# Head of 226 edge rows instead of 210 in a fused GNN and mixture-of-experts kernel, with a new plan of its node tiles

**Trace summary.** How to read it: one execution, slowest core, us unless ns; L and a number is a source line. 1 busy time by engine, 2 the same in 40 slices (tenths; PEclk the granted TensorE clock), 3 DMA queues, 4 the chain that set the end, 5 groups by cost and what they waited for, 6 DMA issues and landing times. The chain is left out here.

```text
span 1652.9 us, 39989 instructions
## 1 busy us (share of the span) xinstructions
PE 1356.5 (82%) x14228; PEld 1166.1 (71%) x14228; DVE 1096.6 (66%) x3967; ACT 707.5 (43%) x1538; POOL 1029.2 (62%) x948
## 2 busy tenths in 40 slices
PE   1168999989999989988888989777465599999991
PEld 1146778877887777877777878666464599999991
DVE  7866765768677676778788888875335455555550
ACT  6323343433445444443333332222122467766760
POOL 2177767667767677766767777677752255555552
PEclk8559999999999999998988899678676799999996
DMA  9666434444444445444444444434841355555556
GB/s 303 172 219 200 128 95 120 126 131 140 135 125 121 125 134 145 144 127 132 137 121 132 145 125 120 112 113 117 321 102 49 93 96 91 96 96 94 95 85 176
DMA packets 136167, 220.59 MB, mean 133 GB/s; under 512 B 27761, under 2 KB 101046, under 8 KB 134688
## 3 DMA queue, kind: packets, MB, share of 16 engines
q0 software_dynamic: 63872, 123.12, 30.2%
q1 hardware_dynamic: 72096, 94.84, 19.2%
HBM read 169.05 MB, written 57.76 MB: 137 GB/s over the span
## 5 line engine op out<-in xcount | busy, mean ns | idle before, releaser
L660 POOL DMA_INDIRECT ring<-h_table,idx x728 | 722.6, 993 | 345.2 <-issue 255.1
L773 ACT ACTIVATE amat<-P 128x300 f16<-128x300 f32 (+3 forms) x608 | 229.9, 427 | 476.4 <-PE P L1628 474.5
L1641 PE MATMUL P<-hs,amat 128*126 128x256 f16 (+4 forms) x2646 | 369.5, 288 | 0.0
L1641 PEld LDWEIGHTS P<-hs,amat 128*126 128x126 f16 (+4 forms) x2646 | 301.8, 141 | 6.9
L714 POOL DMA_INDIRECT out_rows<-yo,xrows x112 | 176.9, 1580 | 161.9 <-DVE yo L1513 113.6
L1129 DVE TENSOR_SCALAR cone<-iota,comb 128x294 f16<-128x294 f16 (+3 forms) x840 | 258.9, 311 | 0.0
L1128 DVE TENSOR_SCALAR lone<-iota,slo 128x128 f16<-128x128 f16 x840 | 222.3, 266 | 26.3 <-PE P L1623 25.9
L1623 PE MATMUL P<-cone,lone 128*128 128x294 f16 (+3 forms) x840 | 167.4, 296 | 44.2 <-ACT amat L773 25.8
L669 POOL DMA_INDIRECT expert_rows<-xrow,slots x100 | 120.8, 1208 | 77.3 <-DVE slots L1258 48.6
L1504 DVE SCALAR_TENSOR_TENSOR gl<-gT,scales,gh 128x512 f16<-128x512 f32 x112 | 84.2, 751 | 126.7 <-ACT gh L897 126.7
L1856 PE MATMUL P<-xh,w_all 128*128 128x256 f16 x896 | 157.2, 274 | 0.0
(11 more groups left out here) (239 smaller groups left out, 2667.4 us busy)
## 6 DMA issues: line engine op xcount, KB each, us to landing
raw<-in_L_ffn_W_dram SPq DMA_DIRECT2D x32, 512.0 KB
xrows<-expert_rows SPq DMA_DIRECT2D x56, 257.0 KB, 3.2
ring<-h_table,idx POOLq DMA_INDIRECT x728
w_parts<-parts SPq DMA_DIRECT2D x16, 512.0 KB, 8.0
w_all<-w_parts SPq DMA_DIRECT2D x8, 1024.0 KB, 21.1
h_in<-h_table SPq DMA_DIRECT2D x25, 250.0 KB
x<-in_x_dram SPq DMA_DIRECT2D x25, 250.0 KB
out_rows<-x SPq DMA_DIRECT2D x25, 250.0 KB
```

What stands on the lines that cost most here:

```text
L660: nc.gpsimd.indirect_dma_start(out=ring[:, r, j, :], out_offset=None, in_=h_dram, in_offset=bass.IndirectOffsetOnAxis(ap=idx[:, slot, g * ...
L773: nc.scalar.activation(amat[:, b % 2, :, s * aw:(s + 1) * aw], P[2 + g % 2][:, 0:HIS * aw].rearrange("p (h w) -> p h w", w=aw), ACT.Copy). ...
L1641: nc.tensor.matmul(to, amat[:, b % 2, hi, 0:used], hs[:, hi, part * D:(part + 1) * D], start=(hi == 0 and part == 0), stop=False)
```

**Starting point.**

- time, median of 3: 1652.22 us (1649.99 to 1654.14)
- profiled execution, its own time: 1654.78 us
- its span, granted TensorE clock: 1652.9 us, 0.879
- PE busy: 1356.5 us (82%)
- DVE busy: 1096.6 us (66%)
- POOL busy: 1029.2 us (62%)
- ACT busy: 707.5 us (43%)

**Reference program.**

```python
N, D, E, R = 6250, 256, 200000, 16
h   = layernorm(x)
msg = h[src] + relvectors[edge_type]
red = segment_sum(msg, dst, N)
x   = x + gru_cell(red, h, w_ih, w_hh, b_ih, b_hh)
y   = layernorm(x)
mask = one_hot(top_k(y @ Wg + bg, 2)).sum(-2)          # 8 experts
g   = gelu(einsum('td,edh->teh', y, W1) + b1)
x   = x + einsum('ted,te->td', einsum('teh,ehd->ted', g, W2) + b2, mask)
```

**Change tried.** The head gets 16 more rows (226), the tail 16 fewer: 166 rows, 83 steps, 664 gathers. The head's last zone, rows 192 to 226, has batches of 17 groups of one chunk (8 batches) where it had 4 batches of 18, so there are 31 batches instead of 27. The head's groups now end 28 half steps ahead of the last step, not 22. The margin with which a tile's rows are held to be in is now six standard deviations and 100 edges instead of a flat 2000 edges. No tile begins before half step 16. Where a tile's sums are read from `acc` moves from its first half step to two half steps later, and a tile may begin that much earlier. `ones3` and `slo_i` get other space in SBUF. By the plan's arithmetic the last tile begins at half step 165 of 166 (before: about 187 of 182), and the head's last group is in half step 137 (before: 159).

```diff
-HEAD = 210
+HEAD = 226
 ZONES = [(0, 32, 4, 4, 32), (32, 60, 2, 4, 28), (60, 100, 2, 6, 20), (100, 150, 1, 5, 25), (150, 192, 1, 6, 21),
-         (192, HEAD, 1, 7, 18)]
+         (192, HEAD, 1, 7, 17)]
...
-FREE_FROM = HALVES - 22
+FREE_FROM = HALVES - 28
...
+def edges_to(t):
+
+    p = sqrt(T * t / N)
+    return E * p, 6 * sqrt(E * p * (1 - p)) + 100
...
-            row = GROUPS if t == TILES - 1 else min(GROUPS, ceil((E * sqrt(T * (t + 1) / N) + SLACK) / GE))
+            row = GROUPS if t == TILES - 1 else min(GROUPS, ceil(sum(edges_to(t + 1)) / GE))
             at = max(at, row - HEAD + 1)
         if t <= BOUNDARY:
-            row = max(0, floor((E * sqrt(T * t / N) - SLACK) / GE))
+            row = max(0, floor((edges_to(t)[0] - edges_to(t)[1]) / GE))
...
-    order, begin, h, left = [], [], 0, list(range(TILES))
+    order, begin, h, left = [], [], WJOBS, list(range(TILES))
     while left:
-        can = [t for t in left if ready[t] <= h]
+        can = [t for t in left if ready[t] <= h + 2]
...
+READ = [h + 2 for h in BEGIN]
...
             def fast_sums(i):
-                t, h = ORDER[i], BEGIN[i]
+                t, h = ORDER[i], READ[i]
...
-                    for i in stage_of(h, 0):
+                    for i in stage_of(h, 2):
                         fast_sums(i)
```

More of the change, by code:

```diff
@@ L231, in limits @@
     for row in range(HEAD, GROUPS):
-        read = [t for t, h in zip(ORDER, BEGIN) if h < row - HEAD + 2 and t >= BOUNDARY]
+        read = [t for t, h in zip(ORDER, READ) if h < row - HEAD + 2 and t >= BOUNDARY]
         lo[row] = T * (max(read) + 1) if read else T * BOUNDARY
@@ L238, in limits @@
         hi[row] = min(hi[row], merge_start(b) + MERGE)
-        read = [t for t, h in zip(ORDER, BEGIN) if h <= ADDED_AT[b] and t <= BOUNDARY]
+        read = [t for t, h in zip(ORDER, READ) if h <= ADDED_AT[b] and t <= BOUNDARY]
         hi[row] = min(hi[row], T * min(read) if read else T * (BOUNDARY + 1))
@@ L315, in gnn_ffn_kernel @@
         wtop = sb("wtop", [3, 1])
-        ones3 = sb("ones3", [3, 128])
         wdiag = sb("wdiag", [3, 3])
@@ L405, in gnn_ffn_kernel @@
         xrow = sb("xrow", [SUB, 2, 2, D + 1])
+        ones3 = xrow[0:3, 0, 0, 0:128]
         x2h = sb("x2h", [128, KT, T], F16)
@@ L422, in gnn_ffn_kernel @@
             to_slots = early.enter_context(nc.sbuf_tensor("to_slots", [GMAX, len(WIDTHS), 128], F32))
+            slo_i = early.enter_context(nc.sbuf_tensor("slo_i", [128, HEAD * GC], I16))
         cone = sb("cone", [128, BUFS, IOTA], F16)
@@ L425, in gnn_ffn_kernel @@
         tone = sb("tone", [128, 2, SC, R], F16)
-        slo_i = sb("slo_i", [128, HEAD * GC], I16)
         slo = sb("slo", [128, HEAD * GC])
@@ L1019, in small_weights @@
                 nc.vector.tensor_scalar(bgb[:, :], bgb[:, :], UP, None, ALU.mult)
-                nc.vector.memset(ones3[:, :], 1.0)
+                nc.vector.memset(ones3, 1.0)
                 nc.vector.tensor_copy(carry[:, :], rowc[:, 0:NE])
@@ L1142, in head_add @@
                     dve.wait_ge(a_added, b)
-                begun = sum(h <= ADDED_AT[b] for h in BEGIN)
+                begun = sum(h <= ADDED_AT[b] for h in READ)
                 if begun:
@@ L1739, in weight_spread @@
                 pe.wait_ge(w_diag, 1)
-                nc.tensor.matmul(P[5][:, 0:3], ones3[:, :], wdiag[:, :], start=True, stop=True).then_inc(w_spread, 1)
+                nc.tensor.matmul(P[5][:, 0:3], ones3, wdiag[:, :], start=True, stop=True).then_inc(w_spread, 1)
             def fast():
```

**Effect.** The edit cost 3.8% of the run time.

The changed kernel takes 1715.54 us (median of 8, 1713.52 to 1718.66) beside 1652.51 us for the kernel before in the same session: a ratio of 1.0381, 95% interval 1.0362 to 1.0400. It is slower by 63 us. Its profiled span is 1712.5 us at a granted clock of 0.883.

What follows compares the result with a forecast made beforehand. The prediction took PE to bound the loop while head groups are in it, POOL after that. First stage +40, second +31, drain -28 and clock -3 us summed to +40 us: 1692 us, range 1645 to 1725.

Steps and rivals of the forecast that it cites:

- the two paces: PE sets the pace while head groups are in the loop, up to about 1129 us; after that POOL does.
- the 64 gathers saved: In the stage with head groups, 993 ns busy each; they save nothing there, since POOL already waits for PE.
- The first stage: Loop while head groups are in it: +54 us of PE work, a quarter swallowed by idle time, +40 us.
- A head product: In the stage with head groups: 392 more products from four more batches, 0.14 us each, 55 us.
- The second stage: From the last head group to the last gather: three steps more, 24 gathers at 1.28 us, +31 us.
- The drain: Behind the last step: about 13 half steps instead of 19, last tile five half steps earlier; some 75 us, -28 us.
- a better clock: Better filled clock, no stage named: 3 us less.
- The way to the other side: First-stage PE idle absorbs new batches, second stage loses its gaps, shorter drain and eight fewer steps remain: 1630 us; faster 0.2.
- Waits for sums that are now made in the same half step: PE possibly waiting for sums VectorE now makes in the same half step; counted as nothing.

**Why the prediction had the direction and most of the size, and where its terms were off.**

The kernel went from 1652.5 to 1715.5 us, +63 us. The main cause is the pair of sizes. The 16 rows moved from gathers to count matrices put TensorE work into the stage that TensorE paces: with the new plan of the tiles in place and the head's groups still ending 22 half steps before the end, 226 rows instead of 210 took 1674.1 instead of 1614.1 us, +60 us, and the trace puts it in the stage with head groups (1045 us instead of 992; TensorE busy 49.4 us more). Ending the groups 28 instead of 22 half steps before the end then leaves more gathers with no head work beside them: 1715.5 instead of 1674.1 us, +41 us, while the second stage grew by 38 us (133 us instead of 95). Against both stands the new plan of the tiles: alone, with both sizes as before, the kernel took 1614.1 us, 38 us less than before. The two sizes work on each other. With 210 rows the earlier end costs only 15 us (1629.4 instead of 1614.1 us), and with the earlier end the 226 rows cost 86 us, so 26 us belong to neither alone. The forecast of +40 us had the direction and the two paces; that it came as near as it did is in part luck, since several errors in the first stage largely cancel.

- **Which engine paces which stage: right.** The forecast said that TensorE sets the pace while there are head groups and GpSimd after that, so the 64 gathers saved are worth nothing. With the groups' end 22 ahead in both, 226 rows instead of 210 left the second stage as it was (95 and 96 us). In the first stage the wait of GpSimd's gathers for TensorE's products grew from 87.6 us to 237.4 us. In the second, GpSimd's 102.50 us busy and 30.2 us of issue fill the 133 us. The Trainium skill ("Perfetto Trace Analysis", Optimization Strategy) says that a kernel can have several regimes, between which the most-contended engine changes. The trace agrees: over the whole span TensorE is busy 82% and GpSimd 57%, but from 1174 to 1307 us TensorE is busy 78.81 and GpSimd 102.50 of 133 us.
- **The first stage: +40 us forecast, +45 us measured, with errors that nearly cancel.** The forecast was 54 us of TensorE work, less a quarter that idle time would swallow. TensorE's busy time grew by 39.9 us (914.72 to 954.62) and its idle time did not swallow anything: it grew by 5 us, from 99.3 to 104.4 us. The work was overpriced. A head product was taken at the group's busy time over its count, 0.14 us; ten of them in a burst take 1.09 us until the next matmul starts, 0.109 us each at full clock, so the 392 are 43 us and not 55, and the busy time of their group grew by 41.2 us (369.5 to 410.7). "TensorE: Matmul & The Clock Gate" in the Trainium skill (Back-to-back issue gap) gives 262 cycles between isolated matmuls of 256 columns, 109 ns at 2.4 GHz by an estimate from it; the trace agrees with 0.109 us.
- **The net of the first stage hid larger parts.** Three separate changes act in it, here added one after the other: the plan's rules -22 us (1014 to 992 us), the rows +53 us, the earlier end +14 us. The forecast gave the plan's rules nothing there and the earlier end a gain of six microseconds or so, since three steps fewer lie in the stage. The rules' gain shows as TensorE idle 84.6 us instead of 99.3 and busy 907.45 instead of 914.72; which of the rules does it was not tried.
- **The second stage: +31 us forecast, +38 us measured.** The mechanism held, the count was short: beside gathers the three more steps bring scatters of tiles. Between the runs with 22 and with 28 half steps GpSimd's operations there rise from 73 to 101, by 22 gathers and 6 scatters, and 28 at 1.32 us are 37 us. By the spans of the two traces the change is 60 us, 20 more than forecast; this term is 7 of them and the first stage 5.
- **The drain: -28 us forecast, -24 us measured** (73 to 49 us). The forecast counted 13 half steps instead of 19, and six of 19 in some 75 us are 24 us, so 28 was more than its own count gives. It named five half steps; the last tile begins six earlier. The 3 us allowed for a better clock cannot be told apart: the stage with head groups went from a granted clock of 0.91 to 0.92, the second stage from 0.71 to 0.74.
- **The way to the other side, idle TensorE time taking up the new batches, did not happen.** It could not be seen from the idle sum that much of that time is waits inside chains between engines. With 403 products left out evenly, 44 us of work, the kernel gained 32 us and TensorE's idle time rose by 8 us; with 392 left out in the first eight batches it gained 28 us. So TensorE's own work paces this stage for the larger part, and some of it is paced with the others. These products were taken from the kernel whose groups end 28 ahead, where the 226 rows cost 86 us; as many products as they add thus give back a third of it. What the rest is, was not taken apart: there are the 64 more chunks with their counts, moves and waits, and the part that rows and earlier end have together. The wait of the count matmuls for ScalarE's moves in that stage was 24.0 us with 210 rows and 38.7 us with 226 (groups ending 22 ahead), but TensorE's idle time as a whole differed by only 3.6 us there.
- **Waits for sums that are now made in the same half step: none was forecast, and none is seen.** With the plan's rules alone the kernel is faster by 38 us, and no wait of TensorE for the sums is among its waits in the first stage, with the rules alone or after the whole change. After the whole change these are the largest:

```profile
PE P L1630 <- ACT amat L780: 46.1, 61, 3.5
PE P L1737 <- DVE mask L1256: 21.8, 7, 6.1
PE P L1720 <- DVE xrow L1230: 18.0, 9, 4.9
```

What stays open: why the first stage became 14 us longer, not shorter, when the groups were to end six half steps earlier with 226 rows. With 210 rows the same step shortened it by 26 us. In both cases some 240 of TensorE's matmuls leave the stage, but with 210 rows it is then busy 27.2 us less and idle 1.2 us more, and with 226 rows busy only 2.2 us less and idle 16.2 us more. The granted clock went from 0.93 to 0.95 in the first case and from 0.93 to 0.92 in the second, each by one trace. With the tiles put back to where they were for the later end, the stage was 7 us shorter, though the kernel took 1720.9 us, as its drain was 12 us longer; so the tiles' places are about half of the 14 us. Denser half steps fit: in the units by which the kernel spreads its head work, each gets 5.75 instead of 5.5 with 226 rows, and 4.7 instead of 4.5 with 210. No run isolates them.

**What to carry to other kernels.**

Moving work from an engine that waits to the one that paces a stage costs the second engine's time, however much it saves on the first: 64 gathers less were worth nothing here, and 16 rows more of counting lengthened the stage by 53 us with 49.4 us of TensorE work. When a static schedule has two stages with different limits, work of the first should fill the second: finishing it six half steps earlier cost 15 us with 210 rows and 41 us with 226. A change that bundles a good part with bad ones is worth splitting; the tile plan alone gave 38 us. Parts can also depend on each other, so it is worth measuring each with and without the other: by one order the 226 rows cost 60 us, by the other 86.

**What the runs showed of the hardware.**

A matmul group's busy time over its count overprices a matmul that runs in short bursts: 0.135 us against 0.109 us from start to start for 256 columns at full clock. Ten in one burst show 0.125 us each.

Work taken from TensorE came back at less than its price, and a lower clock came with it: with 403 products left out the granted clock of the stage was 0.90 instead of 0.92, and the same GRU matmuls took a mean of 307 ns instead of 298. Over the whole span it was 0.876 to 0.888 in four executions, against 0.882 to 0.896 in ten of the changed kernel.

The granted clock is lower where TensorE has less to do: in the changed kernel it is 0.92 in the stage in which TensorE is busy 90% of the time, 0.74 at 59% and 0.60 at 39%. The two levels that the clock switches between are 1.2 and 2.4 GHz by "TensorE: Matmul & The Clock Gate" in the Trainium skill (Part 1: The HAM clock gate), which also says that the idle engine gets the lower one and the busy engine the higher; the stages here agree in direction.

An indirect gather issued by GpSimd (128 rows of the table each) kept it busy 0.98 us on average in the second stage, with 0.3 us of issue before most of them; 101 gathers and scatters took 133 us, 1.32 us each.
